# Output stores issued from ScalarE's queue instead of GpSimd's

## The diff under test

GpSimd keeps only the addition. ScalarE issues each store on its own DMA queue, in unit `u` at two places: the store of tile 2u-3 behind the first copy of the unit, that of tile 2u-2 behind the third, each with a wait for GpSimd's addition of that tile. The last three stores and the wait for all of them stand at ScalarE's end.

```diff
@@ gpsimd
                 nc.gpsimd.tensor_tensor(v, v, zs[:, t % ZS, :, :], ALU.add).then_inc(r_add, 1)
-                pool.wait_ge(r_add, t + 1)
-                n = ROWS * (t % TILES)
-                pool.dma_start(out[t // TILES, :, n:n + ROWS, :], v).then_inc(stored[t % RS], 16)
-            for s in range(RS):
-                pool.wait_ge(stored[s], 16 * (TOTAL // RS))
@@ scalar
+            def store(t):
+                act.wait_ge(r_add, t + 1)
+                n = ROWS * (t % TILES)
+                act.dma_start(out[t // TILES, :, n:n + ROWS, :], res[:, t % RS, :, :]).then_inc(stored[t % RS], 16)
+
@@ scalar, the loop over units
                 for i in range(4):
                     if 2 * u >= EARLY:
                         z_rows(2 * u + i // 2, i % 2)
+                    if i == 0 and u >= 2:
+                        store(2 * u - 3)
+                    if i == 2 and u >= 1:
+                        store(2 * u - 2)
                     slot(p, s + i)
             delta_rows(NB * UNITS - 1)
+            for t in range(TOTAL - 3, TOTAL):
+                store(t)
+            for s in range(RS):
+                act.wait_ge(stored[s], 16 * (TOTAL // RS))
```

## What the kernel has to compute

```python
xf = fftshift(fft2(x, norm='ortho'))
mag = abs(xf).mean(axis=1)
center = mag[:, h0:h0+7, w0:w0+7].reshape(B, 49)
params = relu(center @ w1 + b1) @ w2 + b2
kern = _aniso_kernels(params)                 # (B, 7, 7)
filt = depthwise_conv(concat([xf.real, xf.imag], 1), kern)
rr, ii = einsum('bchw,oc->bohw', filt_real, wr), einsum('bchw,oc->bohw', filt_imag, wr)
out = ifft2(ifftshift(complex(rr, ii)), norm='ortho').real + x
```

## The kernel as it stood

| what | value |
|---|---|
| time, median of 3 runs | 1909.39 us (1898.09 to 1911.58) |
| profiled execution: time, span | 1914.97 us, 1913.2 us |
| PE busy | 1800.8 us (94%) |
| VectorE, ScalarE, GpSimd busy | 983.9, 603.3, 751.0 us |
| chain that ended last | PE 91%, issue 3%, SPq 2% |
| GpSimd waiting for VectorE's `weigh` | 1070.6 us, 128 times |
| VectorE's `gamma_add` waiting for loads of `res` | 83.4 us, 16 times |
| `load_res` in SyncE's queue waiting for stores | 657.5 us, 180 times |
| loads of `res` (in_xm), median from issue to landing | 5.1 us |

### One profiled run, no edit

One profiled execution on the slowest core, in us unless ns is written; L12 is line 12 of the kernel. 1 busy time (PEld: TensorE's weight loads), 2 busy tenths in 40 slices (PEclk: granted clock), 3 DMA queues, 4 the chain that ended last, 5 costly groups with the idle time before them and its releaser, 6 DMA issues.

```text
span 1913.2 us, 36450 instructions
## 1 busy us (share of the span) xinstructions
PE 1800.8 (94%) x14962; PEld 1283.6 (67%) x14962; DVE 983.9 (51%) x2276; ACT 603.3 (32%) x1033; POOL 751.0 (39%) x516
## 2 busy tenths in 40 slices
PE   4887998999989999999999999899998999999996
PEld 1555766777667766677757776677766777677774
DVE  0043657445664455645574465644565446845552
ACT  1242333333332333333324333333333233232221
POOL 0001343433444433433434344343343434445555
PEclk8696999999999999999999999999999999999998
DMA  9971879778797888878898897978888766778863
GB/s 368 367 289 52 314 271 355 266 257 333 276 338 255 296 307 297 321 242 324 291 343 286 265 332 268 354 261 301 314 275 330 243 218 236 252 265 303 284 222 137
DMA packets 149258, 540.82 MB, mean 283 GB/s; under 512 B 17238, under 2 KB 17501, under 8 KB 149094
## 3 DMA queue, kind: packets, MB, share of 16 engines
q1 hardware_dynamic: 112230, 404.26, 61.7%
q0 software_dynamic: 36864, 134.23, 17.6%
HBM read 404.21 MB, written 134.22 MB: 281 GB/s over the span
## 4 chain that ended last, share of the span: by engine, by line
PE 91%; issue 3%; SPq 2%; DVE 1%; ACT 1%; DMA 1%; POOL 0%; DVEq 0%; POOLq 0%
PE ps L442 50%; PE ps L471 8%; PE ps L492 8%; PE ps L459 6%; PE ps L402 5%; PE ps L536 3%; PE ps L560 2%; PE ps L598 2%; PE ps L519 1%; PE ps L429 1%; SPq L328 1%; PE ps L413 1%; PE ps L607 1%; PE ps L528 1%; DMA xn<-in_xn 1%
## 5 line engine op out<-in xcount | busy, mean ns | idle before, releaser
L380 POOL TENSOR_TENSOR res<-res,zs 128x1024 f32<-128x1024 f32 x256 | 604.4, 2361 | 1073.3 <-DVE zs L956 1070.6
L442 PE MATMUL ps<-wrt_sb,xc 128*128 128x256 f32 x4096 | 1001.2, 394 | 0.0
L442 PEld LDWEIGHTS ps<-wrt_sb,xc 128*128 128x128 f32 x4096 | 765.7, 194 | 211.5 <-issue 111.5
L956 DVE SCALAR_TENSOR_TENSOR zs<-zs,wt,ps 128x256 f32<-128x256 f32 x1024 | 412.2, 474 | 328.9 <-PE ps L471 328.9
L969 DVE TENSOR_TENSOR res<-res,ps 128x512 f32<-128x512 f32 x512 | 317.2, 681 | 410.0 <-PE ps L492 326.5
L645 ACT ACTIVATE zs<-ps 128x512 f32<-128x512 f32 x512 | 305.8, 597 | 704.8 <-PE ps L442 704.8
L471 PE MATMUL ps<-dsb,expand_sb 8*128 8x256 f32 x2048 | 155.2, 419 | 42.8 <-issue 41.0
L383 POOL DMA_DIRECT2D out<-res x256 | 146.4, 572 | 80.8 <-POOL res L380 69.5
L492 PEld LDWEIGHTS ps<-comb_sb,turned 32*128 32x128 f32 x4096 | 129.0, 190 | 48.1 <-issue 39.8
L941 DVE SCALAR_TENSOR_TENSOR gd<-bmix,kn,gd 128x256 f32<-128x256 f32 x192 | 149.7, 819 | 19.1 <-ACT gd L645 17.4
L492 PE MATMUL ps<-comb_sb,turned 32*128 32x128 f32 x4096 | 153.6, 287 | 5.5 <-DVE res L969 5.5
(11 more groups left out here) (134 smaller groups left out, 743.9 us busy)
## 6 DMA issues: line engine op xcount, KB each, us to landing
xc<-in_xc SPq DMA_DIRECT2D x256, 512.0 KB, 4.8
res<-in_xm SPq DMA_DIRECT2D x256, 512.0 KB, 5.1
out<-res POOLq DMA_DIRECT2D x256, 512.0 KB, 5.5
xn<-in_xn SPq DMA_DIRECT2D x224, 512.0 KB, 7.6
res<-in_xn SPq DMA_DIRECT2D x32, 512.0 KB, 14.4
comb_sb<-in_comb SPq DMA_DIRECT2D x1, 256.0 KB
wrt_sb<-in_wrt SPq DMA_DIRECT2D x1, 256.0 KB
wrg_sb<-in_wrg SPq DMA_DIRECT2D x1, 256.0 KB
```

The lines of the kernel that those rows point to most:

```text
L380: nc.gpsimd.tensor_tensor(v, v, zs[:, t % ZS, :, :], ALU.add).then_inc(r_add, 1)
L442: last = mm(ps[:, pair, C * i:C * (i + 1)], xc[:, t % XS, h, P * n:P * (n + 1)], wrt_sb[:, h, :], start=(h == 0), stop=(h == CH - 1))
L956: stt(v, v, wt[:, b % 2, n:n + 1], ps[:, 2 + j, C * e:C * (e + 1)], ALU.mult, ALU.add).then_inc(y_set, 1)
```

## Timing with the edit

New time over old: 1.0226, so slower.

The kernel after takes 1950.9 us (median of 4 runs, 1941.56 to 1959.01) against 1909.6 us before (4 runs). The ratio is 1.0226, 95% interval 1.0172 to 1.028: slower, by about 41 us, where 16 us had been forecast; the interval lies on both sides of 2%.

The account below looks back on a forecast made before the run. The prediction took TensorE to bound the kernel: 21 us from late copies, about 5 absorbed, later stores cancelled by sooner landing, so 1909 + 16 = 1925 us, 8 times in 10 between 1902 and 1946 us.

Parts of the forecast that it names:

- TensorE is the bound and freeing GpSimd is worth nothing: Whole kernel: TensorE, 94% busy, bounds it; GpSimd's dropped 0.57 us issues shorten nothing on that path.
- The store delays the fourth copy and so the projection: In a unit, the store ahead of ScalarE's fourth copy to zs starts the projection about 0.5 us late; 21 us.
- absorbed: About 5 of the 21 us fall where TensorE waits for a new chunk anyway, so they cost nothing.
- A plain unit: Unit without small matmuls between spread and projection to hide the late copy; about 27 at 0.55 us: 15 us.
- The later store of tile 2u-3 costs 0.6 us a chunk and the faster queue cancels it: At a chunk's start, store, reload, gamma_add, spread: store 0.6 us later, cancelled by landing about half a microsecond sooner.
- The stores land half a microsecond sooner from ScalarE's queue: Stores took 5.5 us to land, hardware-queue loads 5.1; ScalarE's stores were expected about half a microsecond sooner.

## Afterwards

### Why the prediction was wrong

It forecast 1925 us, between 1902 and 1946. The kernel took 1950.9 us, a ratio of 1.0226 to the kernel before (1.0172 to 1.028).

The main cause is that ScalarE issues a store only where its program has come to, not when the addition is done. Two costs follow, about equal: 26.3 us in 37 units whose fourth copy waits behind a store, and 25.8 us in one unit of each of the first six images, where the stores go out too late for the reload that opens a chunk. About half of the second is TensorE waiting (13.7 us), the other half the same matmuls at a lower granted clock (12.1 us). The end of the kernel gives 6.0 us back.

**TensorE is the bound and freeing GpSimd is worth nothing: right, but for the end of the kernel.** GpSimd's busy time fell from 751.0 to 602.3 us, and its idle time before the addition grew from 1073 to 1347 us. At the end, 5.0 of the 6.0 us given back lie behind the landing of the last store, where GpSimd's program had a DRAIN of 4.97 us to finish; the prediction had no term for that.

**The store delays the fourth copy and so the projection: about right in size, 21 us forecast, of which 5 were to be absorbed, and 26.3 measured, not in its make-up.** No absorption shows in these 37 units. A plain unit was put at 0.55 us and loses 0.60. The prediction took the moment when GpSimd itself issued its store for the release, 0.3 us after the addition, and put the loss down to the wait. In the trace ScalarE issues 0.04 us after the addition, and the copy starts 0.44 us after the issue. With the two waits alone added to the kernel before, and no store on ScalarE, a plain unit lost 0.17 us and the 37 units 10.9 us, so 0.43 us is the issue. The Trainium skill, Perfetto Trace Analysis, section "DMA Instruction — HWDGE (DVE, Sync)", says that the issuing sequencer is free for its next instruction only when the descriptors have been generated and any excess semaphore increments done; by that the copy must wait out the store's issue, and the row of 0.34 us with the copy 0.44 us behind its start agrees. Moving that store, tile 2u-2's, behind the fourth copy took the whole loss of these units away (0.0 us).

**The later store of tile 2u-3 costs 0.6 us a chunk and the faster queue cancels it: this is the step that failed.** It was read from one chunk in the last image, where units are short and no loads for a later image run. There it even came out well: the eleventh unit of the last image went from 15.1 to 11.1 us. The 0.6 us was the length of a copy, which the store was to wait out; in the trace it goes out with the start of that copy (1843.00 and 1842.99), and what delays it is where that copy stands. In images 0 to 5 the seventh unit went from 13.8 us to 17.2 to 19.0. Three things were not followed. The fourth unit of these images takes 18.0 to 19.7 us, and a store whose addition ended in it waits for the first copy of the fifth, 8.5 us later than before as counted from the sixth unit's copy to dsb. SyncE's queue is in program order: a reload that waits for its store holds the loads behind it (in image 3 one goes out at 937.18, when its store has landed, and the xn loads follow at 937.56). And the store of the last of the four tiles whose buffers the chunk needs now goes out 1.9 us after that copy to dsb instead of 0.3 us before it, among the 2 MB of xn loads (behind one to three of the four), and its reload is issued 8.3 us after the store instead of 6.3 (mean of the six). In image 3 TensorE waits 2.91 us for it; its clock, at 2.4 GHz full, is granted at 0.64 on average over the next stretch, so at the lower level of 1.2 GHz for most of it, and 16 matmuls of the mix take 5.03 us instead of 3.72.

That this is the moment of the stores and not their queue is shown from both sides, by one profiled execution each; in the kernel before, and with the two waits alone, all six units took 13.8 us. With all stores left on GpSimd but held back to the moments of the change (to within 0.5 us for the last three of the four tiles), the six units lost 25.8 us too and the kernel took 1929.71 us (ratio 1.008). With the change kept and only 24 of the 256 stores, those ahead of these reloads, put back behind their additions, the six units lost 2.8 us and the kernel took 1927.05 us (ratio 1.0069). Moving the store of tile 2u-2 later by 1.7 us, to spare the copy, raised their loss to 53.8 us and the kernel to 1959.87 us: the two costs pull against each other. Moving the store of tile 2u-3 earlier by 1.9 us lowered it to 10.2 us and the kernel to 1931.6 us. Which of the four stores weighs most was not separated further.

**The stores land half a microsecond sooner from ScalarE's queue: right in direction by luck, and not for the queue.** The median fell from 5.5 to 4.2 us. But with all stores left on GpSimd's queue and only held back it was 4.2 us too, and with stores on ScalarE's queue at other places of its program it was 5.3 to 5.8 us (three kernels): the moment decides it. In the six units the decisive store took longer, 7.4 to 9.2 us against 5.5 to 6.7 before. The last store of the kernel, with no load beside it, landed 2.62 us after its issue on ScalarE's queue and 2.93 us on GpSimd's, 0.3 us apart. The Trainium skill, Advanced Engine Details and Errata, section "DGE: Hardware vs Software", gives about 1 us to the first byte for the software queue and 600 ns for the hardware one; the direction of these 0.3 us agrees.

What stays open: the units outside these two groups differ from the kernel before by 5.6 us in sum in the changed kernel, some up and some down by 3 to 5 us, and by up to 21.0 us in the other profiled executions. The traces tie much of this to TensorE's granted clock: the first unit of an image took 16.3 us at a granted clock of 1.00, 19.6 at 0.83 and 21.2 at 0.76, and the kernel before has it both ways (three times 16.3, three times 19.6). Why the clock falls in one of them and not in another is not shown. The sums over groups therefore explain one execution each; the medians of the last two kernels, about 15 us above the kernel before with the held-back stores and 13 with the 24 put back, are less than the 25.8 and 22.8 us that such sums give. The six seventh units of the trace with 24 stores put back still differ among themselves (14.2 and 16.1 beside 13.8).

### What to carry to other kernels

Before a store moves to another engine's queue, list for each stretch where that engine stands in its program when the data is ready; the store leaves at that place, and the longest stretch sets how late, not the typical one. Then follow what waits for the store's landing to the bounding engine, and read it in every kind of stretch, with the bulk loads that share an in-order queue with the reload. Do not read a median time to landing as a property of the queue before the same moments have been tried on the other one. An issue also takes its own time from the engine that makes it, ahead of everything behind it.

### What the runs showed of the hardware

- A 512 KB store issued by ScalarE has a row of 0.34 us, and the copy behind it started 0.44 us after the row's start; it starts with the dispatch of the copy ahead of it, and does not wait for that copy to end (copy 1831.93 for 0.60 us, store 1831.94).
- The end is shorter when ScalarE issues the last stores: from the last copy to dsb to the end it took 11.4 to 11.9 us in the five kernels where it did, and 17.8 to 17.9 us in the three where GpSimd did. Of this 5.0 us lie behind the landing of the last store (0.5 us to the end against 5.46): GpSimd's program, when it issued the last stores, ends with a DRAIN of 4.97 us behind that landing; in the changed kernel its DRAIN is 3.18 us long and over ahead of it.
- 2 us of a store's moment decided whether it lay ahead of 2 MB of loads or among them: in the six units the reload it allowed was issued 5.6 to 6.8 us after it in the kernel before, and 7.4 to 9.2 us in the changed one.
- The queue alone did not decide how soon a 512 KB store landed: the median was 5.5, 5.4 and 4.2 us in three kernels with all stores on GpSimd's queue, and 4.2, 5.3, 5.3 and 5.8 us in four with all on ScalarE's.
